# Layer 1 of a four-layer cross-attention: the similarity of every fourth head added by TensorE, through an identity product

## What was changed

Of the even heads of layer 1, the first of each quad of heads (n divisible by 4) is no longer VectorE's. TensorE leaves its accumulation open, and adds `ident.T @ semk`, 128 columns of weights and 256 moving, float32, to each of the two halves: 2 products for each of 20 heads. They stand within the pair's products, after both heads' scores of that half; `st_full` is raised by 2 for the whole pair behind the last of them. ScalarE's exponential of such a head waits for `st_full` alone. VectorE adds for the third head of each quad, GpSimd for the odd heads as before.

```diff
+def steered_by_pe(n):
+    return B * H <= n < 2 * B * H and n % 4 == 0
+
 def steered_before(n, by_pool):
-    pool = (n - B * H) // POOL_HEADS
-    return pool if by_pool else n - B * H - pool
+    pool, pe = (n - B * H) // POOL_HEADS, (n - B * H + 3) // 4
+    return pool if by_pool else n - B * H - pool - pe
...
                           qstack[r0:r0 + rows, batch(s), h // 2, :],
-                          start=True, stop=True)
+                          start=True, stop=not steered_by_pe(s * H + h))
+
+            def add_similarity(s, h, c):
+
+                if h == 0 and c == 0:
+                    taken(pe, ("SEMT", s))
+                return mm(bank[plan.st[s * H + h][0]][:, c * S:(c + 1) * S], ident[:], semk[:, s % 3, c * S:(c + 1) * S],
+                          start=False, stop=True)
...
                     for c in range(KT):
                         for i in range(2):
                             ins = score_for_exp(s, h + i, c)
+                            if c == KT - 1 and not steered_by_pe(s * H + h):
+                                ins.then_inc(st_full, 1)
+                        if steered_by_pe(s * H + h):
+                            ins = add_similarity(s, h, c)
                             if c == KT - 1:
-                                ins.then_inc(st_full, 1)
+                                ins.then_inc(st_full, 2)
...
-                if layer(s) == 1:
+                if layer(s) == 1 and not steered_by_pe(n):
                     by_pool = steered_by_pool(n)
                     act.wait_ge(st_steered[by_pool], steered_before(n, by_pool) + 1)
...
                             act.wait_ge(st_steered[i], steered_before((s - 2) * H, bool(i)))
+                        act.wait_ge(st_full, (s - 2) * H)
                     copy(semk[:, s % 3], src[:], 0.5).then_inc(hop_taken[hb], 1)
...
             def steer(s, h):
                 n = s * H + h
-                if h == 0:
+                if h == 2:
                     taken(dve, ("SEMT", s))
...
-                    if 0 <= s < SLOTS and layer(s) == 1 and not steered_by_pool(s * H + h):
+                    if 0 <= s < SLOTS and layer(s) == 1 and not steered_by_pool(s * H + h) and not steered_by_pe(s * H + h):
                         steer(s, h)
```

## The program it belongs to

```python
def _L1_xattn_ref(...):
    q = hidden_states @ Wq
    k_text = text @ Wk                       # text: the first 77 tokens, ip: the other 179
    text_out = softmax(q_h @ k_h.T * scale) @ v_h          # per head
    scores = einsum('bhqd,bhkd->bhqk', q_h, ip_k_h) * scale
    text_probs = softmax(einsum('bqc,bkc->bqk', q, k_text) * scale)
    q_sem = text_probs @ text
    sem = einsum('bqc,bnc->bqn', q_sem, ip) * scale
    fused = scores + SEM_SCALE * sem[:, None, :, :]        # SEM_SCALE = 0.5
    ip_probs = softmax(fused) * spatial_mask[None, None, :, None]
    hs = text_out + ip_probs @ ip_v_h
    return hs @ Wout + bout + residual
```

## Baseline

| | us |
|---|---|
| median of 3 runs (lowest, highest) | 658.36 (657.13, 661.33) |
| the profiled execution's own time | 661.92 |
| its span in the trace | 660.1 |
| busy: TensorE products (PE) | 564.5 (86%) |
| busy: TensorE weight loads (PEld) | 374.3 (57%) |
| busy: VectorE (DVE) | 390.2 (59%) |
| busy: ScalarE (ACT) | 385.7 (58%) |
| busy: GpSimd (POOL) | 153.8 (23%) |

### One profiled run, no edit

One profiled execution on the slowest core, in us unless ns is written; L12 is line 12 of the kernel. 1 busy time (PEld: TensorE's weight loads), 2 busy tenths in 40 slices (PEclk: granted clock), 3 DMA queues, 4 the chain that ended last, 5 costly groups with the idle time before them and its releaser, 6 DMA issues.

```text
span 660.1 us, 12322 instructions
## 1 busy us (share of the span) xinstructions
PE 564.5 (86%) x4116; PEld 374.3 (57%) x4116; DVE 390.2 (59%) x1588; ACT 385.7 (58%) x963; POOL 153.8 (23%) x259
## 2 busy tenths in 40 slices
PE   7276999989999989997977878888898899898885
PEld 4144776667667766765534445455555565564552
DVE  1355555454355445435766899987877877767121
ACT  2114555665567557656655777786656756556561
POOL 6101001100110011013235475751411211202021
PEclk9555899989999999999577899899989999999997
DMA  4967410530261022003105032523523514300000
GB/s 140 229 119 170 107 47 22 126 89 7 57 175 36 8 68 56 8 15 74 36 20 107 11 93 52 106 64 74 127 69 73 131 48 97 75 27 1 26 11 10
DMA packets 61057, 46.43 MB, mean 70 GB/s; under 512 B 4265, under 2 KB 59369, under 8 KB 60997
## 3 DMA queue, kind: packets, MB, share of 16 engines
q1 hardware_dynamic: 58469, 43.62, 28.4%
q10 hardware_dynamic: 2528, 2.04, 1.1%
HBM read 28.03 MB, written 17.61 MB: 69 GB/s over the span
## 4 chain that ended last, share of the span: by engine, by line
PE 62%; DVE 19%; ACT 9%; issue 5%; DMA 3%; POOL 2%; SPq 0%; DVEq 0%; POOLq 0%; ACTq 0%
PE bank L787 21%; PE bank L763 8%; PE bank L795 8%; DVE negmax L1245 7%; PE bank L720 5%; PE bank L816 5%; PE bank L849 4%; PE bank L704 4%; ACT probs L1020 4%; DVE bank L1272 2%; DVE rest L1382 2%; DMA qstack<-q_dram 2%; DVE bank L1260 2%; PE bank L891 1%; ACT qsplit L1000 1%
## 5 line engine op out<-in xcount | busy, mean ns | idle before, releaser
L1245 DVE TENSOR_REDUCE negmax<-bank 128x2 f32<-128x154 f32 (+5 forms) x640 | 202.2, 368 | 26.3 <-PE bank L704 26.0
L1020 ACT ACTIVATE probs<-bank 128x512 f32<-128x512 f32 x280 | 153.8, 596 | 55.6 <-PE bank L720 37.5
L787 PE MATMUL bank<-early_late,probs 128*128 128x269 f32 x640 | 168.6, 406 | 9.8 <-DVE parts_out L1283 9.1
L787 PEld LDWEIGHTS bank<-early_late,probs 128*128 128x128 f32 x640 | 117.3, 193 | 45.5 <-DVE parts_out L1283 17.8
L1053 ACT ACTIVATE bank<-bank 128x256 f32<-128x256 f32 x160 | 59.3, 371 | 72.9 <-PE bank L787 72.2
L720 PE MATMUL bank<-qstack,kstack 54*128 54x256 bf16 (+1 forms) x640 | 65.2, 282 | 35.9 <-ACT probs L1020 14.3
L704 PE MATMUL bank<-kstack,qstack 48*128 48x256 bf16 x640 | 67.2, 287 | 16.4 <-DMA qstack<-q_dram 10.4
L720 PEld LDWEIGHTS bank<-qstack,kstack 54*128 54x128 bf16 (+1 forms) x640 | 20.1, 95 | 87.3 <-ACT probs L1020 44.2
L1565 POOL TENSOR_TENSOR steered<-steered,semk 128x512 f32<-128x512 f32 x40 | 51.4, 1288 | 56.8 <-ACT steered L1000 56.8
L1283 DVE COPY parts_out<-bank 128x13 f32<-128x13 f32 x160 | 24.3, 166 | 68.2 <-ACT bank L1053 67.6
L1543 POOL TENSOR_TENSOR early_late<-vals_wide,colscale 128x26 f32<-128x26 f32 x80 | 17.1, 237 | 203.7 <-PE bank L787 202.8
(11 more groups left out here) (117 smaller groups left out, 684.1 us busy)
## 6 DMA issues: line engine op xcount, KB each, us to landing
kstack<-k_dram SPq DMA_DIRECT2D x32, 240.0 KB
qstack<-q_dram SPq DMA_DIRECT2D x32, 240.0 KB, 4.8
k_dram<-ksplit SPq DMA_DIRECT2D x16, 240.0 KB, 3.6
q_dram<-qsplit SPq DMA_DIRECT2D x16, 240.0 KB, 2.4
k_dram<-ksplit SPq DMA_DIRECT2D x16, 160.0 KB, 2.7
q_dram<-qsplit SPq DMA_DIRECT2D x16, 160.0 KB, 2.0
early_late<-in_text SPq DMA_DIRECT2D x4, 512.0 KB
early_late<-in_text SPq DMA_DIRECT2D x4, 496.0 KB
```

Of the source, the lines that this page charges most:

```text
L787: ins = mm(out[:, 0:E + COLS], probs[:, n % 8, c, qt * P:(qt + 1) * P], text[:, batch(s) % 2, n % RING, c, 0:E + COLS], start=(c == 0), st ...
L1020: nc.scalar.activation(probs[:, n % 8].rearrange("p c q -> p (c q)"), source, ACT.Exp, scale=SCALE).then_inc(probs_ready, 1)
L1245: return nc.vector.tensor_reduce(dst[:, :, g:z], src[:, :, lo:hi].rearrange("p s (g k) -> p s g k", g=z - g), AX.X, ALU.max, negate=True)
```

## A guess before measuring

It took no single engine to bound layer 1: the limit shifts, with VectorE bounding the second half. From 658.4 us, less 7.2 for removed adds, plus 4 for added products, it forecast 655.2 us, between 647.5 and 664.5 us.

## On the chip

New time over old: 1.0245, so slower.

The changed kernel is slower: 677.22 us (671.54 to 681.8), 1.0245 times the time of before [1.0197, 1.0294, the 95% interval].

A forecast was written before the change was run, and what follows sets the result against it.

The forecast's parts named there:

- 7.2 us leave the path with VectorE's 20 adds: Layer 1: VectorE's 40 adds hold 14.3 us of the chain of waits; removing 20 frees half, 7.2 us.
- A float32 product with 256 columns costs 402 to 674 ns, 16 to 27 us for 40: TensorE, layer 1: cost of the 40 added products, from the nearest rows, 674 ns being at the low clock.
- Everything behind a pair's adds starts some 0.8 us later: Quads' first pair: work behind the adds slips some 0.8 us, with 0.7 us less for VectorE to do there.
- A quarter of the 16 us stays on the path, 4 us: TensorE's added products: delay hidden where VectorE has other work, not where TensorE or ScalarE sets the pace; 4 us stay.
- The way to the other side that it named: Shared release delays ScalarE's copy, exponentials and next scores, 16 us against 7.2 gained: 667 us; slower by over 1%, 0.17.
- VectorE limits the second half of the stretch: Layer 1, second half: VectorE bounds the kernel, 27.2 of 30 us busy, against TensorE's 23.6 to 24.7.
- The busier TensorE might keep a higher clock: TensorE with the added products might also keep a higher clock; nothing was counted for it.

## Afterwards

### Why the prediction was wrong

It forecast 655.2 us, a small gain; the kernel took 677.2 us, at a ratio of 1.0245 to the time before. The main cause: the two float32 adds stand in TensorE's order between the scores of a pair of heads and everything that waits on that pair. In a pair read at the upper clock they held up TensorE's products for the row maxima by 1.46 us (from 0.23 to 1.69 us behind the first score) and with them VectorE, and, as both heads are released together behind the adds, ScalarE's copy of the odd head's scores for GpSimd by 1.2 us. With all 40 products kept, but put side by side behind the products for the maxima, and the odd head released ahead of them, the kernel took 659.1 us beside 660.1 before, ratio 1.0009 [0.997, 1.0048].

- **7.2 us leave the path with VectorE's 20 adds: wrong.** With the adds removed and nothing in their place the kernel took 658.0 us beside 660.1, ratio 0.9972 [0.9935, 1.0008]. The step was to take half of a chain's share (10.6% of 135 us for 40 adds) as time that can be deleted. A share tells which work was last, not how far behind the next was: once VectorE was free of them, its maxima waited 18.4 us in this stretch for TensorE's products, where they had waited 2.6.
- **A float32 product with 256 columns costs 402 to 674 ns, 16 to 27 us for 40: too small.** TensorE's busy time rose by 29.3 us, 0.73 us a product. The step took a row's mean for the price of a product, but 402 ns is that of a record, and a float32 product is two of them (80 records for 40 products). By busy time the two rows it went by are 0.56 us a product (9.0 us for 32 records) and 1.05 us (4.2 us for 8), which makes an estimate of 22 to 42 us for 40. At full clock the next product came 0.64 us behind each add.
- **Everything behind a pair's adds starts some 0.8 us later: mis-sized.** It was 1.46 us at full clock: 1.27 us for the two adds, and 0.19 us because the score products stood in two parts. At the lower clock a single add held up to 1.16 us of the chain, against 0.63 at the upper one.
- **A quarter of the 16 us stays on the path, 4 us, as TensorE has idle time and the delay is hidden where VectorE has other work left: the step that turned the sign.** The kernel after stands at ratio 1.0245 and the removal alone at 0.9972, so the addition cost some 2.7%, 18 us. The chain of waits in its trace held 28 us of the new products. VectorE's other work did not hide the delay: its maxima waited 43.1 us for TensorE's products in this stretch, 2.6 before. TensorE's idle time was hardly taken up: before the score products it was still 12.5 us, where it had been 14.5. TensorE had idled there because it waited for VectorE's maxima and ScalarE's exponentials (13.5 of 14.5 us); products put ahead of the inputs of these make them, and so TensorE, wait longer. Behind those inputs, with the odd head released early, the same products left the whole time as it was before (1.0009).
- **The way to the other side that it named, both heads released together, 667 us: right in direction, but only a part of the cause.** With the adds side by side behind the maxima's products and both heads released together behind them, the ratio was 1.0191 [1.0125, 1.0256]; with the odd head released early but the adds ahead of the maxima 1.0113 [1.0044, 1.0181]; side by side with both delays left 1.0195 [1.0102, 1.0287]. Neither delay taken away alone brought the time of before back; both together did. How the loss divides between the two stays open.
- **VectorE limits the second half of the stretch: its busy share was read as a limit.** At 27.2 of 30 us busy it looked full, yet 20 pairs of heads in that half went from 54.87 to only 54.15 us when half of its adds were left out.
- **The busier TensorE might keep a higher clock, counted as nothing: undecided for the changed kernel.** In the traces its granted clock from 303 to 372 us was 0.73, as before; over its four whole executions the mean was 0.921 to 0.948, against 0.914 to 0.930 in nineteen of before. With the odd head released early and the adds behind the maxima's products it was 0.935 to 0.949 over ten, and 0.88 in that stretch of the trace. Near the upper clock that kernel still needed 57.16 us for 20 pairs, 2.3 more than before, so part of its equal time lies where the clock was higher; how much was not isolated. A higher clock alone did not do it: with the odd head released early but the adds ahead of the maxima's products it was 0.939 to 0.949 in the three executions that the ratio of 1.0113 counts.

### What to carry to other kernels

Idle time on an engine that does its work in the program's order was of use here where nobody waited on what came next: put added instructions behind the inputs that other engines wait for, and release each consumer on its own data. Before work is moved off a busy engine, run the kernel with that work just left out: here that removal won 0.3%, not clear of noise, before the other engine had paid anything. Count a row's records per instruction before multiplying its mean.

### What the runs showed of the hardware

A float32 add of 128 x 128 weights and 256 columns held TensorE's order for 0.64 us when a bf16 score product stood on either side, but two adds side by side took 1.06 us until the next bf16 product (400.86 to 401.92 us, with the adds ahead of the maxima's products), 0.53 each, and 0.96 us until the next float32 product (391.01 to 391.97 us, with the odd head released early and the adds behind the maxima's products), 0.48 each. In that last kernel TensorE's busy time for the 40 products was 24.2 us instead of 30.8, with 79 of the 80 records behind 303 us, where both are counted, and more of the stretch at the upper clock; how much of this is the order was not separated:

```profile
L734 PE MATMUL bank<-semk,ident 128*128 128x256 f32 x79 | 24.2, 431 | 0.0
```

The granted clock from 303 to 372 us (the first number behind the five busy times), one trace each, in the kernel before, after, and with the odd head released early and the adds behind the maxima's products:

```profile
303.00:372.00 69.00, 55.21 (x378) 31.79 (x378) 48.34 (x218) 41.66 (x89) 27.18 (x27) 0.73 0.21 47
```

```profile
303.00:372.00 69.00, 59.13 (x338) 32.02 (x340) 37.26 (x178) 35.03 (x76) 23.11 (x23) 0.73 0.19 43
```

```profile
303.00:372.00 69.00, 58.97 (x453) 37.49 (x453) 48.24 (x235) 45.49 (x96) 29.49 (x29) 0.88 0.22 48
```

TensorE was busier after than before (59.1 against 55.2 of 69 us) at the same mean of its two levels, 1.2 and 2.4 GHz; with nearly the same busy time (59.0) and a third more instructions done it stood at 0.88. No run isolates why.
